# Two re-ordered stretches in ScalarE's work list of a causal self attention: keys kept between query copies, exponentials between key copies

## The chip, the cores and the metric

One core of one Trainium2 chip runs the whole program. The metric is the device time of one execution in microseconds (us); the time given for a kernel is the median of its runs. A profiled execution gives the trace from which the rows below are taken.

## The reference

The program is one decoder layer in float32 on x of 8 x 512 x 512: a causal self attention with 16 heads of 32 columns and an extra "moving average" branch, then a cross attention, then a gated feed-forward layer. Only the first is touched:

```python
qk = x @ w_attn.T + b_attn
q, k = jnp.split(qk, 2, axis=-1)
q, k, v = (_heads(q), _heads(k), _heads(x))
scores = jnp.einsum('bhqd,bhkd->bhqk', q, k) * scale
scores = jnp.where(causal, scores, -jnp.inf)
y_ar = jnp.einsum('bhqk,bhkd->bhqd', jax.nn.softmax(scores, axis=-1), v)
...
ka = jax.nn.sigmoid(k2 * scale * 0.02)
ma = jnp.einsum('bhqd,bhkd->bhqk', qa, ka)
y_ma = jnp.einsum('bhqk,bhkd->bhqd', ma, e)
out = merge(y_ar) @ w_proj.T + b_proj + (merge(y_ma) @ w_proj.T + b_proj)
```

## The kernel before

The self attention works on 8 batch elements b with 4 groups g of 4 heads each, 32 groups in all; a group is written here as b.g (3.2 is the third group of the fourth element). Each engine has its own list of instructions, in the order in which the functions are called in its `batch` function; semaphores tie the lists together. Within the list of group b.g, ScalarE exponentiates the scores of that group and, between these, prepares the queries and keys of the **next** group, whose row maxima TensorE and VectorE find in the second half of the same group.

Products are made in split precision: a value is held as a high part (fp32r) and a low part, stacked in the tiles `qs` and `ks`. For one group ScalarE and its neighbours do this:

- TensorE turns the row maxima (`turn_max`, L491; the group's start in this document), then projects the next group's keys (`project(..., "k")`, L421 to L423, 12 matmuls), scores keys 0 and 1, turns `ka`, and projects "k2" (12 matmuls). The PSUM tile `p_work` has two banks that are used in turn: "k2" goes into the bank of "k", so it waits until `keep_k` has read that bank.
- ScalarE copies the turned maxima (`keep_max`, L774), keeps the next queries with their bias (`keep_q`, L711, PSUM to `q_all`), and copies the four heads of `q_all` (32 partitions each) into `qs` (`high_q`, L727). It keeps the next keys (`keep_k`, L717, PSUM to a slot of `ka`) and copies their four heads into `ks` (`high_k`, L727). `exps` (L759) are twelve exponentials; 0 to 3 belong to the first key tile, one for each head.
- VectorE subtracts each high part from what was kept (`low_q`, `low_k`, L876).
- SyncE waits for all four copies of a stack and then issues a DMA that repeats the high parts in another block of the same tile (`twice`, L265: 256 KB, queries first, then keys). Around them it issues the maxima (L275), in g = 0 the next element's rows ahead of them (L294), in g = 2 four stores behind them (L284).
- TensorE may start key scores n when exponential n - 2 is made (L458). `values(b, g, 0)` (L504) waits for GpSimd's triangle mask (L337, L339), which waits for exponential 3. The next group's first `query_scores` (L479) waits for `q_lo`, `k_lo`, `q_twice` and `k_twice` (L469 to L472), and everything later on TensorE stands behind it.

ScalarE's order before is in L797 to L813: `keep_max`, `keep_q`, four `high_q`, `keep_k`, exponentials 0 and 1, `keep_ka`, four `high_k`, exponentials 2 to 5, `make_ka`.

Of the kernel before, what the change touches and what calls it, by code (L numbers as in the profile page):

```python
# [56 lines left out]
def self_attention(nc, x, w_attn, b_attn, w_k2, b_k2, w_proj, b_proj, x1):  # L57
# [18 lines left out]
    with stack:  # L76
# [110 lines left out]
        def use(b, g, name):  # L187

            if isinstance(b, int):
                n = USE[(b, g, name)]  # L190
                return n % 2, n // 2
            n = USE[(2, g, name)] - 2 * PER_ELEMENT
            return n % 2, b * (PER_ELEMENT // 2) + n // 2
# [26 lines left out]
        def before(b, g):  # L220
            return (b, g - 1) if g else (b - 1, GROUPS - 1)

        def later(b, c):
            return (b, c) if c < GROUPS else (b + 1, c - GROUPS)
# [14 lines left out]
        with nc.Block() as block:  # L239
# [441 lines left out]
            def _(act):  # L681
# [5 lines left out]
                def high_x(b, k, place):  # L687
                    filled(act, place)
                    act.activation(xh[:, k, :], p_work[:, place[0], :], ACT.Copy).then_inc(s["xh_made"], 1)

                def high_proj(k):
                    place = use(0, 0, PROJ_TURNS[k])
                    filled(act, place)
                    act.activation(wh["proj"][:, k, :], p_work[:, place[0], :], ACT.Copy).then_inc(s["proj_hi"], 1)

                def make_ka(b, c):

                    place = use_group(b, c, "k2")
                    filled(act, place)
                    at_least(act, s["k_lo"], GROUPS * b + c)  # L700
                    act.activation(ka[:, c % KA_RING, :], p_work[:, place[0], :], ACT.Tanh, scale=0.5 * SLOPE * ATT_SCALE,
                                   bias=bk2_c[:, c:c + 1]).then_inc(work_read[place[0]], 1)
                    taken(act, place)
                    act.activation(ka[:, c % KA_RING, :], ka[:, c % KA_RING, :], ACT.Copy, scale=0.5 * ATT_SCALE, bias=0.5 * ATT_SCALE)\
                        .then_inc(s["ka_made"], 1)

                def keep_q(b, c):
                    t, place = GROUPS * b + c, use_group(b, c, "q")
                    filled(act, place)
                    at_least(act, s["qa_made"], t)  # L710
                    act.activation(q_all[:, :], p_work[:, place[0], :], ACT.Identity, bias=bq_c[:, c:c + 1])\  # L711
                        .then_inc(work_read[place[0]], 1)

                def keep_k(b, c):
                    place = use_group(b, c, "k")
                    filled(act, place)
                    act.activation(ka[:, (c + 1) % KA_RING, :], p_work[:, place[0], :], ACT.Identity, bias=bk_c[:, c:c + 1])\  # L717
                        .then_inc(work_read[place[0]], 1)

                def high_stack(stacked, kept, name, b, c, made, heads):  # L720

                    t, slot = GROUPS * b + c, c % SLOTS
                    taken(act, use_group(b, c, name))
                    at_least(act, s["key_scores"], NS * (t - 1))
                    for h in heads:
                        fr = slice(h * HEAD, (h + 1) * HEAD)
                        act.activation(stacked[0:HEAD, slot, h, :], kept[fr, :], ACT.Copy).then_inc(s[made], 1)  # L727

                def high_q(b, c, *heads):
                    high_stack(qs, q_all, "q", b, c, "q_hi", heads)  # L730

                def high_k(b, c, *heads):
                    high_stack(ks, ka[:, (c + 1) % KA_RING, :], "k", b, c, "k_hi", heads)

                def keep_ka(b, c, at):
                    place = use(*at, "ka")
                    filled(act, place)
                    act.activation(ka_rows[:, :, :], p_work[:, place[0], 0:(TT - 1) * P].rearrange("p (j d) -> p j d", j=TT - 1), ACT.Copy)\
                        .then_inc(work_read[place[0]], 1)

                def keep_far(b, c, at):
                    place = use(*at, "far")
                    filled(act, place)
                    blocks = p_work[:, place[0], 0:(TT - 1) * P].rearrange("p (j d) -> p j d", j=TT - 1)
                    for h in range(GROUP):
                        fr = slice(h * HEAD, (h + 1) * HEAD)
                        kept = act.activation(state[fr, :, fr], blocks[fr, :, fr], ACT.Copy)
                    kept.then_inc(work_read[place[0]], 1)

                def exponentials(b, g, n):  # L750
                    t = GROUPS * b + g
                    kt, heads = K_STEPS[n]
                    act.wait_ge(s["key_scores"], NS * t + n + 1)
                    if not first_of(t) or kt >= 2:
                        act.wait_ge(s["pv_done"], TT * t + kt - 1)
                    start = min(kt * P, SEQ - WIDE)
                    width = SEQ - start
                    src = p_key[:, n % 2, 0:len(heads) * width].rearrange("p (h q) -> p h q", q=width)[:, :, kt * P - start:width]
                    act.activation(probs(kt, slice(heads[0], heads[-1] + 1), kt * P, SEQ), src, ACT.Exp, scale=ATT_SCALE)\  # L759
                        .then_inc(s["exp_made"], 1)  # L760

                def high_z(b, g):
                    if g == 0 and not first_of(b):
                        filled(act, use(b, 1, OUTS[TT - 1]))
                    act.wait_ge(s["z_made"], GROUPS * b + g + 1)
                    act.activation(zh[:, g, :], y[:, :], ACT.Copy).then_inc(s["zh_made"], 1)  # L766

                def keep_max(b, c):

                    t = GROUPS * b + c  # L770
                    act.wait_ge(s["max_turned"], t + 1)
                    if not first_of(t):
                        act.wait_ge(max_placed[(c - 1) % SLOTS], DMA * fills(b, c - 1))
                    act.activation(negmax_t[:, :], p_query[0:GROUP * TT, 0, 0:P], ACT.Copy).then_inc(s["max_kept"], 1)  # L774
# [12 lines left out]
                def batch(b, first, last):  # L787
                    for g in range(GROUPS):
                        after = not last or g < GROUPS - 1
                        some = not (first and g == 0)  # L790
                        at, prev, next_ = (b, g), before(b, g), later(b, g + 1)

                        def exps(*steps):
                            for n in steps:
                                exponentials(b, g, n)

                        keep_max(b, g)  # L797
                        if after:
                            keep_q(*next_)
                            high_q(*next_, 0, 1, 2, 3)  # L800
                            keep_k(*next_)
                        exps(0, 1)
                        if some:
                            keep_ka(*prev, at)
                        if after:
                            high_k(*next_, 0, 1, 2, 3)
                        exps(2, 3, 4, 5)
                        if after:
                            make_ka(*next_)
                        exps(6, 7)  # L810
                        if some:
                            keep_far(*prev, at)
                        exps(8, 9, 10, 11)  # L813
                        if g == 0 and first:
                            for k in range(KT):
                                high_proj(k)
                        if g == 2 and not last:
                            for k in range(KT):
                                high_x(b + 1, k, use(b, 2, X_TURNS[k]))
                        if some:  # L820
                            high_z(*prev)

                elements(act, batch)
                tail, end = (BATCH - 1, GROUPS - 1), (BATCH, 0)
                keep_ka(*tail, end)
# [1474 lines left out]
```

## Time and profile before

| | us |
|---|---|
| median of 3 runs (2919.45 to 2926.48) | 2919.59 |
| the profiled execution, whole time | 2916.41 |
| its span, first to last instruction | 2914.7 |
| of that, self attention from the first group's start to the last group's end | 1105.14 |

Mean granted TensorE clock over the span: 0.969 of 2.4 GHz. TensorE is busy for 90% of the span, VectorE for 64%, ScalarE for 43%, GpSimd for 10%. In the timeline view each line is a run of like instructions on one engine: start, length, engine, line, what is written and read, their number, and in brackets the idle time ahead of it and what ended that. A length covers all instructions of the line.

### The profile page before, as it was taken

What the parts mean: (1) busy time and instruction counts of PE and PEld (TensorE: products, weight loads), DVE (VectorE), ACT (ScalarE), POOL (GpSimd) and SP (SyncE); (2) the same over time, 40 slices, a digit from 0 to 9 for tenths busy, and PEclk for the clock granted to TensorE, in tenths of its full rate; (3) what the DMA queues carried; (4) which work ended last, traced back from release to release, by engine and by line L of the source; (5) the groups of instructions that cost most, each with busy time, mean ns of one, the idle gap of its engine ahead of it and who ended that gap; (6) DMA issues with size and microseconds to landing.
All of it is one profiled execution on the core that took longest, in us unless ns stands there. A gap on an engine that the chain in (4) does not pass through costs nothing. (4 is left out here: it accounts for less than half of the span.)

```text
span 2914.7 us, 43042 instructions
## 1 busy us (share of the span) xinstructions
PE 2637.0 (90%) x15344; PEld 1747.3 (60%) x15344; DVE 1856.9 (64%) x2680; ACT 1241.3 (43%) x2216; POOL 305.1 (10%) x465
## 2 busy tenths in 40 slices
PE   7989999999999997688989989898989689999999
PEld 5666666666666664444545545454555278888887
DVE  5776667676666764566877787877777363333332
ACT  4454444444444533245555455555555232222221
POOL 1111212121111111101010000001010000000000
PEclk8999999999999998799999999999999899999999
DMA  3111111111111111311111111111111230010000
GB/s 120 30 52 41 48 45 45 44 45 44 45 45 45 45 30 37 123 44 34 55 55 62 44 51 44 51 44 47 47 47 27 78 117 29 29 33 29 32 33 19
DMA packets 62726, 140.93 MB, mean 48 GB/s; under 512 B 9352, under 2 KB 10376, under 8 KB 57480
## 3 DMA queue, kind: packets, MB, share of 16 engines
q1 hardware_dynamic: 62592, 138.97, 16.1%
q8 instruction: 105, 1.72, 0.2%
q14 instruction: 29, 0.24, 0.0%
HBM read 71.05 MB, written 25.17 MB: 33 GB/s over the span
## 5 line engine op out<-in xcount | busy, mean ns | idle before, releaser
L1802 DVE TENSOR_REDUCE xa_negmax<-xa_p_query 128x1 f32<-128x512 f32 x512 | 343.1, 687 | 177.0 <-PE xa_p_query L1462 171.3
L1647 ACT ACTIVATE xa_prob<-xa_p_key,xa_m_scale 128x512 f32<-128x512 f32 x512 | 335.6, 686 | 186.4 <-PE xa_p_key L1448 180.8
L904 DVE TENSOR_REDUCE sa_negmax<-sa_p_query 128x1 f32<-128x384 f32 (+3 forms) x384 | 226.7, 599 | 219.0 <-PE sa_p_query L487 218.0
L1448 PE MATMUL xa_p_key<-xa_qs,xa_ks 98*128 98x512 f32 x512 | 208.3, 438 | 51.4 <-ACT xa_prob L1647 48.5
L1462 PE MATMUL xa_p_query<-xa_ks,xa_qs 97*128 97x512 f32 x512 | 227.4, 449 | 29.2 <-DVE xa_negmax L1802 26.3
L1462 PEld LDWEIGHTS xa_p_query<-xa_ks,xa_qs 97*128 97x128 f32 x512 | 97.2, 191 | 188.0 <-DVE xa_negmax L1802 146.1
L2232 DVE SCALAR_TENSOR_TENSOR ff_h<-ff_pu,ff_silu 128x512 f32<-128x512 f32 x96 | 66.4, 691 | 210.0 <-ACT ff_silu L2154 209.7
L1448 PEld LDWEIGHTS xa_p_key<-xa_qs,xa_ks 98*128 98x128 f32 x512 | 96.1, 194 | 152.7 <-ACT xa_prob L1647 126.2
L2154 ACT ACTIVATE ff_silu<-ff_pg 128x512 f32<-128x512 f32 x96 | 57.3, 597 | 293.5 <-PE ff_pu L2104 293.5
L479 PE MATMUL sa_p_query<-sa_ks,sa_qs 96*128 96x256 f32 (+2 forms) x512 | 167.7, 371 | 5.9 <-issue 2.2
L461 PE MATMUL sa_p_key<-sa_qs,sa_ks 97*128 97x256 f32 (+2 forms) x512 | 139.0, 363 | 18.2 <-ACT sa_prob_even L759 11.3
L2117 PE MATMUL ff_pd<-ff_wd,ff_hh 128*128 128x512 f32 x384 | 154.4, 402 | 0.0
L2104 PE MATMUL ff_pu<-ff_xh,ff_wu 128*128 128x512 f32 x384 | 152.5, 397 | 0.0
L2104 PE MATMUL ff_pg<-ff_xh,ff_wg 128*128 128x512 f32 x384 | 152.5, 397 | 0.0
L1479 PE MATMUL xa_p_out<-xa_prob,xa_v 128*32 128x512 f32 x1024 | 141.4, 624 | 11.9 <-DVE xa_y L1812 4.1
L2104 PE MATMUL ff_pg<-ff_xl,ff_wg 128*128 128x512 f32 x384 | 152.1, 396 | 0.0
L2104 PE MATMUL ff_pu<-ff_xl,ff_wu 128*128 128x512 f32 x384 | 152.0, 396 | 0.0
L2117 PE MATMUL ff_pd<-ff_wd,ff_hl 128*128 128x512 f32 x384 | 151.4, 394 | 0.0
L1485 PE MATMUL xa_p_sum<-xa_prob,xa_ones 128*32 128x512 f32 x1024 | 146.6, 647 | 0.0
L461 PEld LDWEIGHTS sa_p_key<-sa_qs,sa_ks 97*128 97x128 f32 x512 | 80.3, 191 | 94.8 <-issue 55.0
L766 ACT ACTIVATE sa_zh<-sa_y 128x512 fp32r<-128x512 f32 x32 | 20.2, 632 | 269.8 <-DVE sa_y L936 269.8
L421 PE MATMUL sa_p_work<-sa_xh,sa_w_k_hi 128*128 128x512 f32 x256 | 106.8, 417 | 18.8 <-ACT sa_ka L717 18.2
(225 smaller groups left out, 5800.9 us busy)
## 6 DMA issues: line engine op xcount, KB each, us to landing
sa_rows<-in_x SPq DMA_DIRECT2D x8, 1024.0 KB, 6.7
sa_qs<-sa_qs SPq DMA_DIRECT2D x32, 256.0 KB, 2.9
sa_ks<-sa_ks SPq DMA_DIRECT2D x32, 256.0 KB, 2.9
sa_res<-in_x SPq DMA_DIRECT2D x8, 1024.0 KB, 5.4
x<-sa_res SPq DMA_DIRECT2D x32, 256.0 KB, 3.3
xa_rows<-x SPq DMA_DIRECT2D x8, 1024.0 KB, 5.6
xa_v_next<-in_ctx SPq DMA_DIRECT2D x8, 1024.0 KB, 5.4
xa_qs<-xa_qs SPq DMA_DIRECT2D x32, 256.0 KB, 2.9
```

The costliest lines, as they stand in the source:

```text
L421: pe.matmul(out, lhs_hi(k), rhs_hi(k), start=(k == 0), stop=False)
L461: mm = pe.matmul(p_key[:, n % 2, i * WIDE:i * WIDE + SEQ - start], ks[0:ROWS, slot, h, kt * P:(kt + 1) * P], qs[0:ROWS, slot, h, start:SEQ ...
L479: pe.matmul(out, qs[0:MAX_ROW, slot, h, qt * P:(qt + 1) * P], ks[0:MAX_ROW, slot, h, 0:stop], start=(i == 0), stop=False, skip_group_check ...
L904: dve.tensor_reduce(dst, src, AX_X, ALU.max, negate=True).then_inc(s["max_made"], 1)
L1448: pe.matmul(p_key[:, n % 2, :], ks[0:ROWS, slot, h, kt * P:(kt + 1) * P], qs[0:ROWS, slot, h, :], start=True, stop=True).then_inc(s["key_s ...
L1462: pe.matmul(p_query[:, n % 2, :], qs[0:MAX_ROW, slot, h, qt * P:(qt + 1) * P], ks[0:MAX_ROW, slot, h, :], start=True, stop=True).then_inc( ...
L1479: pe.matmul(p_out[h * HEAD:(h + 1) * HEAD, :], v[:, kt, g * P + h * HEAD:g * P + (h + 1) * HEAD], prob[:, (GROUP * kt + h) % P_RING, :], s ...
L1485: mm = pe.matmul(p_sum[h * HEAD:(h + 1) * HEAD, :], ones[:, :], prob[:, (GROUP * kt + h) % P_RING, :], start=(kt == 0), stop=(kt == TT - 1))
L1647: act.activation(prob[:, n % P_RING, :], p_key[:, n % 2, :], ACT.Exp, scale=m_scale[:, 0:1]).then_inc(s["exp_made"], 1)
L1802: dve.tensor_reduce(negmax[:, h, qt:qt + 1], p_query[:, n % 2, :], AX_X, ALU.max, negate=True)\
L2104: mm = pe.matmul(bank[:, m % 2, :], w[:, k, m * P:(m + 1) * P], part[:, k, :], start=(k == 0 and part is xh), stop=(k == KT - 1 and part i ...
L2117: mm = pe.matmul(pd[:, t % 2, :], part[:, m, t * P:(t + 1) * P], wd[:, m, :], start=(m == 0 and part is hh), stop=(m == HT - 1 and part is ...
```

## The change

ScalarE's list in the group loop is put in another order; no instruction is added or taken away, and no other engine's list changes. `keep_k` moves ahead of the third query copy. Exponential 0 stands between the third and the fourth query copy, exponential 1 behind the fourth. Exponential 2 stands between the second and the third key copy, exponential 3 between the third and the fourth. `high_q` and `high_k` are called three times each in place of once, and each call begins with its two waits (L723, L724), so these are repeated.

```diff
                         if after:
                             keep_q(*next_)
-                            high_q(*next_, 0, 1, 2, 3)
+                            high_q(*next_, 0, 1)
                             keep_k(*next_)
-                        exps(0, 1)
+                            high_q(*next_, 2)
+                        exps(0)
+                        if after:
+                            high_q(*next_, 3)
+                        exps(1)
                         if some:
                             keep_ka(*prev, at)
                         if after:
-                            high_k(*next_, 0, 1, 2, 3)
-                        exps(2, 3, 4, 5)
+                            high_k(*next_, 0, 1)
+                        exps(2)
+                        if after:
+                            high_k(*next_, 2)
+                        exps(3)
+                        if after:
+                            high_k(*next_, 3)
+                        exps(4, 5)
                         if after:
                             make_ka(*next_)
```

## Rows read from the trace of the kernel before

**Rows 1.** The page's part 1, busy time of each engine over the span
```profile
PE 2637.0 (90%) x15344; PEld 1747.3 (60%) x15344; DVE 1856.9 (64%) x2680; ACT 1241.3 (43%) x2216; POOL 305.1 (10%) x465
```
**Rows 2.** Timeline of TensorE in group 3.2, which starts at 529.93
```profile
532.56 0.39 PE L423 MATMUL sa_p_work<-sa_xh,sa_w_k_lo 128*128 128x512 f32 x1
...
534.54 0.50 PE L421 MATMUL sa_p_work<-sa_xh,sa_w_k_hi 128*128 128x512 f32 x1 [0.79 <-ACT sa_ka L717]
...
538.82 0.92 PE L461 MATMUL sa_p_key<-sa_qs,sa_ks 97*128 97x384 f32 x2 [0.33 <-ACT sa_prob_even L759]
540.51 1.06 PE L504 MATMUL sa_p_out<-sa_prob_even,sa_v 128*32 128x512 f32 x8 [0.77 <-POOL sa_prob_even L339]
...
542.82 0.41 PE L479 MATMUL sa_p_query<-sa_ks,sa_qs 96*128 96x256 f32 x2
```
**Rows 3.** Timeline of ScalarE in group 3.2
```profile
531.18 2.59 ACT L727 ACTIVATE sa_qs<-sa_q_all 32x512 fp32r<-32x512 f32 x4
533.80 0.69 ACT L717 ACTIVATE sa_ka<-sa_p_work,sa_bk_c 128x512 f32<-128x512 f32 x1
534.38 1.08 ACT L759 ACTIVATE sa_prob_even<-sa_p_key 128x512 f32<-128x512 f32 x2
535.34 0.50 ACT L738 ACTIVATE sa_ka_rows<-sa_p_work 128x384 f32<-128x384 f32 x1
535.71 2.58 ACT L727 ACTIVATE sa_ks<-sa_ka 32x512 fp32r<-32x512 f32 x4
538.20 1.05 ACT L759 ACTIVATE sa_prob_even<-sa_p_key 128x512 f32<-128x512 f32 x2
539.30 0.97 ACT L759 ACTIVATE sa_prob_odd<-sa_p_key 128x384 f32<-128x384 f32 x2
540.29 0.69 ACT L701 ACTIVATE sa_ka<-sa_p_work,sa_bk_c 128x512 f32<-128x512 f32 x1
```
**Rows 4.** Timeline of SyncE's queue in group 3.2: the key repeat
```profile
538.32 0.51 SPq L265 DMA_DIRECT2D sa_ks<-sa_ks  x1
```
**Rows 5.** DMA issues of group 3.2: number, size, us from issue to landing
```profile
sa_ks<-sa_ks SPq DMA_DIRECT2D x1, 256.0 KB, 3.3
```
**Rows 6.** Group 3.1, from 487.95: SyncE's issue of the key repeat
```profile
496.42 0.52 SPq L265 DMA_DIRECT2D sa_ks<-sa_ks  x1
```
**Rows 7.** Group 3.1: DMA issues, us from issue to landing
```profile
sa_ks<-sa_ks SPq DMA_DIRECT2D x1, 256.0 KB, 2.9
```
**Rows 8.** Group 3.1: timeline of TensorE, first query scores
```profile
500.85 0.41 PE L479 MATMUL sa_p_query<-sa_ks,sa_qs 96*128 96x256 f32 x2
```
**Rows 9.** Group 3.0, from 455.71: SyncE's issue of the key repeat
```profile
464.20 0.51 SPq L265 DMA_DIRECT2D sa_ks<-sa_ks  x1
```
**Rows 10.** Group 3.0: DMA issues, us from issue to landing
```profile
sa_ks<-sa_ks SPq DMA_DIRECT2D x1, 256.0 KB, 5.5
```
**Rows 11.** Group 3.0: timeline of TensorE, first query scores
```profile
469.77 0.48 PE L479 MATMUL sa_p_query<-sa_ks,sa_qs 96*128 96x256 f32 x2 [0.90 <-issue]
```
**Rows 12.** Group 0.0, from 51.46: timeline of ScalarE
```profile
55.84 0.69 ACT L717 ACTIVATE sa_ka<-sa_p_work,sa_bk_c 128x512 f32<-128x512 f32 x1 [0.51 <-PE sa_p_work L423]
56.43 1.08 ACT L759 ACTIVATE sa_prob_even<-sa_p_key 128x512 f32<-128x512 f32 x2
57.38 2.57 ACT L727 ACTIVATE sa_ks<-sa_ka 32x512 fp32r<-32x512 f32 x4
```
**Rows 13.** Timeline of ScalarE in the cross attention
```profile
1328.98 1.14 ACT L1638 ACTIVATE xa_yh<-xa_y 128x512 fp32r<-128x512 f32 x2
1330.02 1.29 ACT L1647 ACTIVATE xa_prob<-xa_p_key,xa_m_scale 128x512 f32<-128x512 f32 x2
```
**Rows 14.** Timeline of TensorE in group 7.1, from 1046.82
```profile
1057.40 1.56 PE L504 MATMUL sa_p_out<-sa_prob_even,sa_v 128*32 128x512 f32 x8 [0.84 <-POOL sa_prob_even L339]
...
1061.35 0.41 PE L479 MATMUL sa_p_query<-sa_ks,sa_qs 96*128 96x256 f32 x2
```
**Rows 15.** Busy time by stretch in group 7.1; third number from the end: granted clock
```profile
1057.84:1061.25 3.41, 3.41 (x18) 1.08 (x11) 0.00 (x0) 0.62 (x1) 0.00 (x0) 0.50 0.00 0
```

## The prediction

> **What bounds the kernel now.** I read the page's part 1 first: TensorE is busy for 90% of the span, ScalarE for 43% [rows 1], so an edit of ScalarE's order is worth only what TensorE waits for ScalarE, or will wait. Then TensorE's timeline in one steady group, 3.2 [rows 2], for its gaps between the group's start (529.93) and the next group's first query scores (542.82). There are three: 0.79 us ahead of the "k2" projection, until ScalarE has kept the keys; 0.33 ahead of key scores 4, until exponential 2; 0.77 ahead of the first value product, until GpSimd has masked what exponential 3 wrote. They come to 1.89 us a group, and the pattern returns in nearly all of the 31 groups that prepare a next one. The change aims at all three. Behind 542.82 TensorE has next to no idle time, so the start of those query scores, called q0 below, carries the rest of the group one for one.
>
> ScalarE's timeline [rows 3] shows why the gaps cannot be treated one by one: from 531.18 to past 540.29 its lines follow each other without a bracket. In that stretch ScalarE is itself the bound. Last, SyncE's queue [rows 4]: at 538.32, just when the last key copy ends (535.71 + 2.58 = 538.29), the repeat of the keys is issued, and it lands 3.3 us later [rows 5], at 541.62. q0 needs it. It has 1.2 us to spare in 3.2. In g = 1 and g = 3 it lands at 496.42 + 2.9 = 499.32 for a q0 at 500.85, 1.5 us to spare [rows 6 to 8]. In g = 0 it has none: 464.20 + 5.5 = 469.70, q0 at 469.77 [rows 9 to 11].
>
> **The change part by part**, in the times of group 3.2.
>
> *Keys kept earlier.* Copies take 0.65 us each from start to start (four in 2.59) [rows 3]. After two of them ScalarE is free at 532.46, but the key projection ends at 532.56 + 0.39 = 532.95 [rows 2]. So ScalarE now waits about 0.5 us for TensorE, as it does in group 0.0, where the same line waits 0.51 [rows 12]. The keys are kept at 533.68 in place of 534.49; the gap of 0.79 closes.
>
> *Joins.* What two neighbouring ScalarE lines cost depends on how they join. An exponential starts 0.09 before the copy ahead of it ends (538.20 against 538.29), the first key copy starts 0.13 before the end of what stands ahead (535.71 against 535.84). But the four copies of a stack add 0.02 between them, and `make_ka` starts 0.02 after an exponential's end (540.29 against 540.27) [rows 3]. In the cross attention two copies and an exponential that all read from partition 0 overlap by 0.10 (1330.02 against 1330.12) [rows 13]. All joins that I looked at fit one reading: a line that reads SBUF from another partition than the last line that read SBUF begins only when the one ahead has ended. By that reading the third and fourth query copies, all four key copies and nothing else in the new order start without overlap. The trace of before has no copy of heads 1 to 3 behind an exponential; the first head's copy behind one overlaps by 0.13 (57.38 against 57.51) [rows 12]. So each of these joins costs between -0.13 and +0.02; I take +0.02, the value of every copy of those heads so far, and keep the other end as a rival.
>
> *Exponential 3.* It has one key copy less ahead of it (-0.65), the wait of 0.5 and about 0.14 of lost overlap more: it ends at 539.23 against 539.25 (538.20 + 1.05) [rows 3]. So the gap ahead of the first value product stays almost whole. GpSimd's mask may gain a little, since it will find a pause between VectorE's subtractions; values then start at 540.2 to 540.5 (540.51 before), and TensorE would be ready for q0 2.31 us later (542.82 - 540.51) [rows 2], at 542.5 to 542.8.
>
> *The last key copy.* It pays the wait (+0.50), the two exponentials that now stand ahead of it (two of 0.57, less their overlap: +0.96) and the lost overlap (+0.14): 1.60 us later, at 539.89. SyncE's repeat is queued behind exactly this. In 3.2 it lands at 539.92 + 3.3 = 543.2, and q0 follows about 0.1 after, near 543.35, **0.53 later than before**. The wait of TensorE has not gone; it has moved to q0, and query scores, near products and the second value product all stand behind it. In g = 1 and 3 the shift is 1.5 to 1.6 against 1.5 to spare: +0.1. In g = 0 the repeat stands behind a megabyte of rows and the query repeat in the same queues; a plain repeat needs 2.9 us [rows 7], so the later issue (465.8) could land at 468.7, ahead of today's 469.70. I take +0.1 there, with 0 and 1.6 as ends. VectorE's last key subtraction follows the copy and ends near 540.6, long before q0. The four extra pairs of waits cost nothing while ScalarE's queue runs ahead under lines of 0.5 to 0.7 us; today's boundary between `keep_ka` and the key copies shows no gap at all [rows 3].
>
> *Sum of the waits.* g = 2: 7 groups x 0.53 = 3.7; 15 groups of g = 1 and 3 x 0.1 = 1.5; g = 0: 7 x 0.1 = 0.7; the first group, where keys come late already [rows 12] and two query copies now follow them: 0 to 2.4, I take 1.5. Together 7.4 us.
>
> *The clock.* TensorE's idle time ahead of the first value product gets longer in one place. Turning `y` ends 0.8 earlier; key scores 4 then wait for exponential 2 (538.10), key scores 5 for exponential 3, which has a copy ahead of it now, and the values for the mask: about 0.45 + 0.7 + 0.4 = 1.6 us around two short products, against 0.33 + 0.77 = 1.1 today [rows 2]. In group 7.1, after a wait of 0.84 at the same place, the granted clock was 0.50, that is 1.2 GHz, from 1057.84 to 1061.25, and from the first value product to q0 it took 1061.35 - 1057.40 = 3.95 us in place of 2.31 [rows 14, 15, 2]: 1.64 us more. Two of the 31 groups show this now. With more idle time I expect it in more of them. Some of the 1.64 falls into the wait for the repeat (0.45 us in g = 1 and 3, 0.8 in g = 2, over 1 in g = 0), so I price one at 0.9. How many there will be no row tells; I take ten, 9 us, less the two of today (about 3): +6. Ends: -3 (none) and +25 (all).
>
> *Total.* 2916.41 + 7.4 + 6 = 2929.8 against the profiled execution, whose span is 2914.7. The median of the runs lies 3.2 above that execution, so I forecast **2933**.
>
> **The rivals.** *The joins overlap (faster).* If copies placed behind exponentials overlap like the first head's does, five joins save 0.15 each, and the last key copy ends near 539.2, 0.9 later than now. The repeat then lands 0.6 us ahead of the old q0 in g = 1 and 3 and 0.15 in g = 2, and TensorE, whose exponential 3 comes 0.55 earlier, can use it: 15 x 0.6 + 7 x 0.15, less 1 in the first group, is 9 us less: 2910.5. It decides from where the last key copy ends less than 1.45 us later than now in g = 1 and 3, 1.1 in g = 2. For it speaks the one row of group 0.0 [rows 12]; against it every copy of heads 1 to 3. The Trainium skill, page "ScalarE: Activation LUTs", section "What ACT_TABLE_LOAD costs", states that back-to-back activations overlap by about 93 ns, without exception for these copies; by that rule this rival would be the outcome. The trace agrees for exponentials (0.09) and disagrees for the copies of one stack (+0.02) [rows 3].
>
> *Half of that.* If some of the five joins overlap, odd groups gain 0.3, g = 2 loses 0.2, the first group loses 1: 2919.6 - 4.5 + 1.4 + 1 = 2917.5, no change.
>
> *The waits alone.* The clock falls no more often than now, or less: 2919.6 + 7.4 - (0 to 3) = 2924 to 2927.
>
> *The key repeat in g = 0 carries its whole delay:* 7 x 1.5 more than I counted, 2943.5. Against it speaks that it is not its issue that makes it late there.
>
> *It does not do what it says* in one sense is part of the forecast: keys can't be kept before they are projected, so half of the gain in ScalarE's order is spent waiting.
>
> **How the numbers follow.** Forecast 0.45, repeat in g = 0 0.08, waits alone 0.20, half 0.13, overlap 0.14. About 0.3% (8.8 us) is what a measurement of this kernel can tell from no change. Over that: nine tenths of the forecast, all of the g = 0 case, a quarter of the waits alone: 0.54. Faster by more: four fifths of the overlap case, 0.11. The rest, 0.35, is within. The range leaves out most of the overlap case below and a clock that falls in almost every group above: 2914 to 2945.
>
> **What would show it.** In the changed kernel's trace of a g = 2 group: ScalarE idle about 0.5 ahead of `keep_k`, until L423; no idle time on TensorE ahead of "k2"; the last key copy at about +9.95 from the group's start (8.36 now), the repeat landing at +13.3, and TensorE idle ahead of q0 until that landing. Copies of heads 2 and 3 starting before the exponential ahead of them ends would prove the joins wrong. Stretches of 0.50 granted clock should stand behind first value products, more than two of them. The forecast is wrong if q0 is still released by TensorE's own order.

## The result, and the profile after

The changed kernel takes **2950.72 us** (median of four runs, 2948.54 to 2951.69), the kernel before 2920.24 in runs beside it: ratio 1.0099, 95% interval 1.0081 to 1.0116. It is slower, as forecast, but by 30 us in place of 13, and the time lies 5.7 us above the range. The profiled execution took 2948.54 us with a span of 2946.8.

Part 1 of its page, which answers to [rows 1]:

```profile
PE 2668.5 (91%) x15344; PEld 1752.8 (59%) x15344; DVE 1855.9 (63%) x2680; ACT 1239.1 (42%) x2216; POOL 296.9 (10%) x465
```

TensorE has the same 15344 instructions and is busy 31.5 us longer; but for its own weight loads (+5.5 us) nothing else is. The stretch view of self attention shows the reason. It runs from the turn of the maxima of group 0.0 to that of 7.3; the columns are start and end, length, busy time of TensorE, its weight loads, VectorE, ScalarE and GpSimd, then the mean granted clock of TensorE, DMA share and GB/s. The kernel before:

```profile
51.46:1120.60 1069.14, 983.39 (x7438) 679.29 (x7438) 740.51 (x1080) 489.33 (x987) 173.95 (x343) 1.00 0.17 46
```

The kernel after:

```profile
49.48:1157.70 1108.22, 1018.67 (x7437) 688.47 (x7438) 740.90 (x1080) 486.81 (x987) 166.14 (x343) 0.96 0.16 44
```

Self attention is 39.1 us longer: 35.3 us of it are busy time of TensorE on the same instructions, 3.8 idle time. The stages around it give 7 back (cross attention 3.9, the start 2.0, the stretch from the last group to the cross attention 1.2). Such shifts are not the change's: cross attention, whose code is the same in all kernels here, takes 1140 to 1152 us in the executions profiled. The clock fell from 1.00 to 0.96. Summed over the record of the granted clock, TensorE stood at 0.50 (1.2 GHz) for 6.8 us of self attention before and for 78.5 us after. Below, "lowered time" is this sum; a stretch that began ahead of the first group is left out of it (2.9 us of one lie in that group before and after), but the first group is counted among those with lowered time. Lowered time and sums by group are read from one profiled execution of each kernel.

One group of 3.2's kind with the full clock, as read before. Timeline of TensorE in 3.2, which now starts at 544.48, answering to [rows 2]:

```profile
548.28 0.50 PE L421 MATMUL sa_p_work<-sa_xh,sa_w_k_hi 128*128 128x512 f32 x1
...
552.70 0.44 PE L461 MATMUL sa_p_key<-sa_qs,sa_ks 97*128 97x384 f32 x1 [0.49 <-ACT sa_prob_even L759]
553.83 0.44 PE L461 MATMUL sa_p_key<-sa_qs,sa_ks 97*128 97x384 f32 x1 [0.69 <-ACT sa_prob_even L759]
554.70 1.07 PE L504 MATMUL sa_p_out<-sa_prob_even,sa_v 128*32 128x512 f32 x8 [0.43 <-POOL sa_prob_even L339]
...
557.87 0.47 PE L479 MATMUL sa_p_query<-sa_ks,sa_qs 96*128 96x256 f32 x2 [0.70 <-issue]
```

ScalarE in the same group, answering to [rows 3]:

```profile
547.53 0.69 ACT L717 ACTIVATE sa_ka<-sa_p_work,sa_bk_c 128x512 f32<-128x512 f32 x1 [0.52 <-PE sa_p_work L423]
548.25 0.63 ACT L727 ACTIVATE sa_qs<-sa_q_all 32x512 fp32r<-32x512 f32 x1
548.78 0.57 ACT L759 ACTIVATE sa_prob_even<-sa_p_key 128x512 f32<-128x512 f32 x1
549.38 0.63 ACT L727 ACTIVATE sa_qs<-sa_q_all 32x512 fp32r<-32x512 f32 x1
549.92 0.57 ACT L759 ACTIVATE sa_prob_even<-sa_p_key 128x512 f32<-128x512 f32 x1
...
553.20 0.57 ACT L759 ACTIVATE sa_prob_even<-sa_p_key 128x512 f32<-128x512 f32 x1
553.80 0.63 ACT L727 ACTIVATE sa_ks<-sa_ka 32x512 fp32r<-32x512 f32 x1
```

SyncE's queue in the same group, answering to [rows 4]:

```profile
554.45 0.51 SPq L265 DMA_DIRECT2D sa_ks<-sa_ks  x1
```

and the DMA issues there (us from issue to landing last), answering to [rows 5]:

```profile
sa_ks<-sa_ks SPq DMA_DIRECT2D x1, 256.0 KB, 3.3
```

The gap ahead of k2 is gone (548.28 carries no bracket); the wait for the keys has moved to ScalarE (0.52), and TensorE idles ahead of key scores 4, key scores 5, the values and q0: 0.49 + 0.69 + 0.43 + 0.70 = 2.31 us within 5.7, where before it was 1.89 within 6.8. q0 comes 13.39 after the group's start (12.89 before).

3.2 has the full clock. Most groups have not. Group 2.2, from 397.88, in TensorE's timeline:

```profile
411.34 0.48 PE L479 MATMUL sa_p_query<-sa_ks,sa_qs 96*128 96x256 f32 x2 [0.76 <-issue]
...
415.16 1.51 PE L504 MATMUL sa_p_out<-sa_prob_odd,sa_v 128*32 128x384 f32 x8
416.44 1.40 PE L504 MATMUL sa_p_sum<-sa_prob_odd,sa_ones 128*32 128x384 f32 x8
```

and three stretches in the view by stretch, the first of this group, the others of 2.3:

```profile
414.21:417.61 3.40, 3.40 (x22) 1.33 (x20) 0.47 (x2) 0.96 (x4) 0.91 (x2) 0.50 0.69 196
444.93:448.33 3.40, 3.40 (x16) 0.57 (x16) 1.11 (x2) 1.72 (x4) 0.00 (x0) 0.50 0.39 82
451.76:455.16 3.40, 3.40 (x22) 1.73 (x22) 0.68 (x2) 0.96 (x4) 0.69 (x2) 0.50 0.00 0
```

TensorE never idles in them; it does the same work at 0.50. The first and the third lie behind q0, on the path that carries the rest of the group. Of the 31 groups, the 20 with lowered time are 38.6 us longer than before, the other 11 together 0.5. By the place in the group: from the group's start to q0 the 31 groups are together 15.7 us longer, behind q0 23.4. Eight of the 23 lowered stretches lie ahead of q0, fifteen behind it, and these fifteen cost 1.57 us each (23.6 us in the 14 groups that have them). Of the eight, 4.2, from 690.32, shows one whose cost is in part absorbed: its q0 needs no wait for the repeat and comes at 14.17, in place of 12.89 before and 13.39 in 3.2 at full clock (TensorE's timeline):

```profile
704.49 0.40 PE L479 MATMUL sa_p_query<-sa_ks,sa_qs 96*128 96x256 f32 x2
```

By their number g in the batch: g = 0 is 1.3 us longer in all, g = 1 6.2, g = 2 13.1, g = 3 18.5. Four groups of g = 3 carry something more. There the key repeat lands late and q0 waits for it, as in 3.3 (TensorE's timeline):

```profile
594.24 0.48 PE L479 MATMUL sa_p_query<-sa_ks,sa_qs 96*128 96x256 f32 x2 [1.96 <-issue]
```

In the DMA view of 579.5 to 594.3 (packets, MB and share of a queue; then size and us from issue to landing):

```profile
q8 instruction: 1, 0.02, 0.8%
...
sa_ks<-sa_ks SPq DMA_DIRECT2D x1, 256.0 KB, 4.6
```

A fetch of code, one packet of 16 KB, was on one of the 16 DMA engines for 0.8% of 16 x 14.8 us = 1.9 us, and the key repeat took 4.6 in place of 2.9 [rows 7]. In 4.3, where the queue of instructions has no packet, it took 2.9. TensorE had the full clock up to q0 in 3.3, so the 1.80 us by which q0 comes later there than before are the late repeat's alone.

### The profile page after: what moved, and what is told of

It reads as the page before. It is cut to its first block and busy times, and to the rows that moved or that the text cites. A ratio compares the mean times of both kernels' runs of the same rounds, so it can differ in the third digit from the quotient of the medians.

```text
span 2946.8 us, 43162 instructions
## 1 busy us (share of the span) xinstructions
PE 2668.5 (91%) x15344; PEld 1752.8 (59%) x15344; DVE 1855.9 (63%) x2680; ACT 1239.1 (42%) x2216; POOL 296.9 (10%) x465
## 5 line engine op out<-in xcount | busy, mean ns | idle before, releaser
L759 ACT ACTIVATE sa_prob_even<-sa_p_key 128x512 f32<-128x512 f32 x192 | 107.8, 580 | 48.3 <-PE sa_p_key L461 48.3
```

## The experiments

**Theory A**: the loss is the lowered clock, which follows when the change gathers TensorE's idle time; **theory B**: it is the waits themselves, ScalarE's order and the later key repeat. The medians of the kernel before beside the runs were 2917.5 to 2919.2 us. All runs with unread products add work that nothing reads, in the form

```
+ def fill_in(n):
+     for _ in range(n):
+         pe.matmul(p_query[:, 1, :], wh["q"][:, 0, 0:P], wh["k"][:, 0, :], start=True, stop=True)
```

**e1: TensorE kept busy in the changed kernel.** `fill_in(2)` ahead of key scores 4, `fill_in(3)` ahead of 5, `fill_in(2)` ahead of the first values, `fill_in(1)` ahead of q0.

> The changed kernel, with eight more 128x128x512 products for each group on TensorE, written to a bank of p_query that is free there and read by nobody: two ahead of key scores 4, three ahead of key scores 5, two ahead of the first value product, one ahead of q0. They take some 0.23 us each and fit into idle time; no other engine's list changes. Theory A (the lower clock behind TensorE's idle time is the loss): the lowered stretches go from 21 to 3 or fewer, and about 25 us come back: 2920 to 2932 us, ratio to the kernel before 1.000 to 1.004. Theory B (the later key repeat and ScalarE's order are the loss, the clock only goes along): nothing comes back, 2948 to 2955 us, as the waits are the same.

2951.12 us, ratio to before 1.0124 (1.0097 to 1.0152): the expectation of theory A for the time (2920 to 2932) failed. Self attention alone, in the view by stretch of the profiled execution, went theory A's way, but less far than expected (six lowered stretches in place of three or fewer, 16.7 us back in place of 25):

```profile
51.79:1143.34 1091.55, 1046.15 (x7685) 718.23 (x7686) 740.80 (x1080) 487.20 (x987) 166.33 (x343) 0.99 0.17 45
```

TensorE's timeline at the end of group 1.3:

```profile
323.29 0.27 PE L495 MATMUL sa_p_query<-sa_ident,sa_negmax 128*16 128x128 f32 x1 [1.94 <-issue]
```

It is 16.7 us shorter than after, with 20.5 us of lowered time in place of 78.5. But at the end of four groups of g = 3 TensorE now stands 1.7 to 1.9 us for nothing that the profile shows, with two more instructions (weights and product) for each of some 250 products; that these are late to be brought in is a guess, no run shows it. And cross attention took 7.6 us more than in the execution after. So products are no free probe, and a control was due (e6).

**e2 and e3: one half of the change each.** e2 takes the keys' half, e3 the queries':

```
e2:  high_k(*next_, 0, 1); exps(2); high_k(*next_, 2); exps(3); high_k(*next_, 3); exps(4, 5)
e3:  high_q(*next_, 0, 1); keep_k(*next_); high_q(*next_, 2); exps(0); high_q(*next_, 3); exps(1)
```

> The kernel before with only the key half of the change: exponential 2 between the second and third key copy, 3 between the third and fourth; the queries in the old order. By ScalarE's joins exponential 3 ends at +8.7 from the group's start (9.3 to 9.4 before) and the last key copy at +9.3 to +9.4 (8.4). Theory A: the first value product starts at +9.9 (10.6), q0 at +12.4 in g = 1 and 3 (12.9) and +12.8 in g = 2, less idle time in one place, no more lowered stretches than before: 8 to 13 us faster, 2907 to 2912. Theory B (a later key repeat costs): the repeat is 0.95 later, so 0 to 8 us slower, 2920 to 2928.

2944.70 us, 1.0097 (1.0075 to 1.0118): slower, where theory A expected a gain, and outside theory B's 2920 to 2928 too. Key scores 2 stand behind k2, k2 still waits for the keys, and so exponential 2 waits (ScalarE's timeline of 3.2, from 540.66):

```profile
548.56 0.60 ACT L759 ACTIVATE sa_prob_even<-sa_p_key 128x512 f32<-128x512 f32 x1 [0.85 <-PE sa_p_key L461]
```

Self attention in the view by stretch:

```profile
51.01:1145.03 1094.02, 997.71 (x7438) 679.93 (x7438) 740.29 (x1080) 485.94 (x987) 166.16 (x343) 0.99 0.16 45
```

This is theory B's loss: 0.85 us of ScalarE, a later last key copy, q0 0.5 later in g = 1 and 3, 0.9 in g = 2. The 23 groups at full clock are 11.0 us longer in all. The other eight (23.9 us of lowered time) are 13.9 longer, so the clock has its part in e2 as well.

> The kernel before with only the query half: keys kept between the query copies, exponentials 0 and 1 around the fourth; key copies and exponentials 2 to 5 in the old order. By the joins the last key copy ends at +9.0, exponential 2 at +9.5, 3 at +9.95; q0 about 0.3 later than before, released by TensorE's own order, not by the repeat. Theory A: TensorE stands idle for 1.8 us in a row ahead of key scores 4, more than in the changed kernel, and most groups get a lowered stretch behind it: 2950 to 2970. Theory B: the waits alone, 22 groups at 0.3: 2924 to 2930.

2958.74 us, 1.015 (1.0123 to 1.0178), worse than both halves together. Here key scores 4 wait 1.81, all in one place, and the clock falls behind it in two groups of three (TensorE's timeline of 3.2):

```profile
554.83 1.17 PE L461 MATMUL sa_p_key<-sa_qs,sa_ks 97*128 97x384 f32 x2 [1.81 <-ACT sa_prob_even L759]
556.17 1.93 PE L504 MATMUL sa_p_out<-sa_prob_even,sa_v 128*32 128x512 f32 x8 [0.17 <-POOL sa_prob_even L339]
```

Self attention in the view by stretch:

```profile
48.15:1159.58 1111.43, 1015.34 (x7437) 689.31 (x7437) 739.14 (x1080) 493.42 (x987) 167.30 (x343) 0.96 0.16 44
```

The eight value products take 1.93 in place of 1.07. The 20 groups with lowered time (89.1 us) are 40.0 us longer, the 11 others 2.3.

**e4 and e5: the idle time moved, and nothing else.** e4 keeps the keys ahead of the last query copy only; e5 is e4 with `fill_in(3)` ahead of key scores 4:

```
-                            high_q(*next_, 0, 1, 2, 3)
+                            high_q(*next_, 0, 1, 2)
                             keep_k(*next_)
+                            high_q(*next_, 3)
```

> The kernel before with one swap: the keys are kept ahead of the last query copy, nothing else moves. ScalarE's times shift by 0.2 at most, the last key copy ends at +8.5 to +8.6, q0 stays at +12.9. Only TensorE's idle time moves: the 0.8 ahead of k2 goes, and the same 0.7 to 0.9 comes back ahead of key scores 4, next to the 0.8 ahead of the values. Theory A: 10 to 25 groups get a lowered stretch at about 1.6 each though no wait has grown: 2932 to 2960. Theory B: no change, 2918 to 2924.

2936.70 us, 1.0068 (1.0041 to 1.0096). TensorE's timeline of group 2.2, from 398.05:

```profile
407.09 0.92 PE L461 MATMUL sa_p_key<-sa_qs,sa_ks 97*128 97x384 f32 x2 [1.14 <-ACT sa_prob_even L759]
408.64 1.06 PE L504 MATMUL sa_p_out<-sa_prob_even,sa_v 128*32 128x512 f32 x8 [0.63 <-POOL sa_prob_even L339]
409.52 1.87 PE L504 MATMUL sa_p_sum<-sa_prob_even,sa_ones 128*32 128x512 f32 x8
...
412.13 0.63 PE L479 MATMUL sa_p_query<-sa_ks,sa_qs 96*128 96x256 f32 x2
```

Self attention in the view by stretch:

```profile
51.69:1143.30 1091.61, 1003.45 (x7437) 685.95 (x7437) 740.15 (x1080) 493.44 (x987) 171.46 (x343) 0.97 0.16 45
```

The gap of 0.79 ahead of k2 and the one of 0.33 ahead of key scores 4 have become one of 1.14; with the 0.63 ahead of the values that is 1.77 us in a group, no more than the 1.89 of before. In groups of g = 1 to 3 with the full clock, q0 is where it was, within 0.02 us: no wait on the path grew. Still 15 groups with lowered time (54.6 us) are 23.5 us longer, and the 16 others 1.0 shorter.

> The kernel before, with only the keys kept ahead of the last high part of the queries (in the earlier run this alone took 2936.70 us at 14 lowered stretches in self attention, while no wait of its undisturbed groups differed from before), and in each group three unread 128x128x512 products on TensorE ahead of key scores 4, where it idles 1.1 us since its wait for k2 is gone. The products are work added; nothing reads them. Theory A (the loss is the lowered clock behind idle that stands together): lowered stretches in self attention fall from 14 to 6 or fewer, and with some 1.65 us less for each the time falls to 2918 to 2928. Theory B (the loss is order on ScalarE, the key repeat or code): TensorE's fillers change nothing there, 2932 to 2944.

2918.39 us, **0.9998 (0.9984 to 1.0012)**: the whole loss of e4 is back, by work that nothing reads. TensorE's timeline of the same group, here from 388.31:

```profile
397.35 0.92 PE L461 MATMUL sa_p_key<-sa_qs,sa_ks 97*128 97x384 f32 x2 [0.43 <-ACT sa_prob_even L764]
398.89 1.07 PE L508 MATMUL sa_p_out<-sa_prob_even,sa_v 128*32 128x512 f32 x8 [0.62 <-POOL sa_prob_even L339]
399.78 1.04 PE L508 MATMUL sa_p_sum<-sa_prob_even,sa_ones 128*32 128x512 f32 x8
...
401.19 0.40 PE L479 MATMUL sa_p_query<-sa_ks,sa_qs 96*128 96x256 f32 x2
```

Self attention in the view by stretch:

```profile
49.34:1116.82 1067.48, 1001.34 (x7530) 691.71 (x7530) 739.91 (x1080) 493.52 (x987) 171.33 (x343) 1.00 0.17 46
```

Key scores 4 and the values start as far from the group's start as in e4 (9.04 and 10.58 us); the first thing that differs is the second half of the value products, 1.04 in place of 1.87, and q0 comes at 12.88 in place of 14.08 us. This settles that idle time in one place lowers the clock, and that the clock alone costs this. 3.4 us of lowered time are left.

**e6 and e8: what the products cost, and fewer of them.** e6 is the kernel before with three products ahead of k2, one ahead of key scores 4, three ahead of the first values, one ahead of q0. e8 is the changed kernel with `fill_in` of 1, 2 and 1 ahead of key scores 4, 5 and the first values.

> The kernel before with eight unread products in each group, as in the filled run of the changed kernel, but where its own idle lies: three ahead of k2 (0.79 us idle), one ahead of key scores 4 (0.33), three ahead of the first value product (0.77), one ahead of q0. The products are work added; nothing reads them. It is the control for the filled run of the changed kernel (2951.12 us): what the products cost or give by themselves. Theory A: before has two lowered stretches there, so there is next to nothing to win; the products lie in idle time, 2915 to 2925. If the products cost by themselves (more instructions to fetch on TensorE, five stalls of 1.7 to 1.9 us ahead of the turn of the maxima in the filled run's trace), 2928 to 2940, and the change against its own control costs less than against before.

2928.67 us, 1.0035 (1.0022 to 1.0048). One product stands over its idle time in each group (+0.24 us), and four groups of g = 3 end with a stall as in e1 (TensorE's timeline):

```profile
604.37 0.27 PE L495 MATMUL sa_p_query<-sa_ident,sa_negmax 128*16 128x128 f32 x1 [1.81 <-issue]
```

Self attention in the view by stretch:

```profile
51.03:1129.26 1078.23, 1036.28 (x7685) 720.46 (x7685) 739.51 (x1080) 490.33 (x987) 172.29 (x343) 0.99 0.17 46
```

So eight products cost some 9 us by themselves (1078.23 - 1069.14), and e1 is to be read against that.

> The changed kernel with four unread products in each group in place of the eight of the earlier filled run: one ahead of key scores 4, two ahead of key scores 5, one ahead of the first value product. The products are work added; nothing reads them. Theory A: between the changed kernel (22 lowered stretches) and the filled run (6): 8 to 16 lowered stretches, self attention some 8 to 12 us shorter than in the changed kernel, 2936 to 2946; with fewer instructions than eight products bring, the stalls of 1.7 to 1.9 us ahead of the turn of the maxima are fewer than five. Theory B: no change in self attention, 2948 to 2954.

2945.97 us, 1.0088 (1.0061 to 1.0114); the intervals of e8 and of the changed kernel overlap. In the profiled execution self attention is 1096.33 us, 11.9 shorter than after, with 44.4 us of lowered time, and TensorE's stalls of e1 are gone. That execution took 2951.48, as cross attention took 1151.35 us in it (1139.92 after). Why cross attention is long there, and in the executions of e1, e9 and e12, stays open.

**e7: the order with the smallest waits.** e4, and of the key copies only the last behind exponentials 2 and 3:

```
...
+                            high_k(*next_, 0, 1, 2)
+                        exps(2, 3)
...
+                            high_k(*next_, 3)
+                        exps(4, 5)
```

> The change's waits made as small as the trace allows: keys kept ahead of the last high part of the queries only, and of the key copies only the last goes behind exponentials 2 and 3, so that it stands in the time in which exponential 4 waits for key scores 4. By waits alone: exponential 5 ends some 0.3 us earlier than before, the last key copy ends some 1.1 us later than before and not 1.6, the key repeat lands at about 12.4 us of the group (12.85 where it takes 3.4), and the first query scores of the next group start 0 to 0.4 us earlier than before: 2906 to 2918. By the lowered clock (theory A): k2's gap is gone as in the third, the idle stands together ahead of key scores 4 and 5, 10 to 15 lowered stretches come at 1.65 us each, less the 0 to 8 us won: 2918 to 2936.

2926.31 us, 1.0024 (1.0009 to 1.0038). Both halves of the expectation show. In eleven of the fifteen groups of g = 1 and 3 q0 starts 0.30 to 0.34 us earlier than before, as 12.58 in 3.3, from 572.13 (TensorE's timeline below). In three (0.1, 2.3 and 4.3) it starts 0.6 to 1.4 later, as the key repeat took 3.4 to 4.6 us there; the fifteenth is 7.1, which had a lowered stretch before.

```profile
584.71 0.47 PE L479 MATMUL sa_p_query<-sa_ks,sa_qs 96*128 96x256 f32 x2 [0.22 <-issue]
```

Self attention in the view by stretch:

```profile
49.31:1133.58 1084.27, 1004.60 (x7438) 683.62 (x7438) 744.78 (x1080) 486.45 (x987) 169.38 (x343) 0.98 0.16 45
```

The 17 groups at full clock gain 3.6 us (1.9 of it in 7.1, whose lowered stretch is gone); the 14 with lowered time (44.4 us in all) lose 18.7.

**e9, e10 and e11: e7 with its idle time filled.** One product ahead of key scores 4 and two ahead of the first values, and ahead of q0 one (e9), none (e10), or three in g = 0 and 2 and one in the others (e11).

> The kernel with only the last key copy behind exponentials 2 and 3 (2926.31 us, 13 lowered stretches in self attention; its 17 undisturbed groups together 3.6 us shorter than before), and in each group four unread products of 128x128x512 where its trace shows TensorE idle: one ahead of key scores 4 (0.48 us idle), two ahead of the first value product (0.58), one ahead of q0 (0.2 to 0.6). The products are work added; nothing reads them. Theory A: the lowered stretches fall from 13 to 5 or fewer, at 1.65 us each some 13 us come back, and the kernel stands at 2908 to 2917, a little under before; a collision of the key repeat with a code fetch (1.4 us in two groups) may stay. Theory B: as without products, 2922 to 2930.

2917.08 us, 1.0002 (0.9988 to 1.0016), at the upper end of theory A's range; 20.5 us of lowered time. The profiled execution was the longest of twelve, 2930.07, with 1151.73 in cross attention.

> The same with three products: one ahead of key scores 4 and two ahead of the first value product, none ahead of q0, where the idle of 0.55 us in one group of four stays. The products are work added; nothing reads them. Theory A: the lowered stretches behind q0 of that group (four of its eight groups had one) come back in part: 3 to 9 lowered stretches, 2912 to 2922. If the product ahead of q0 stands on the path where the repeat lands early, this one is the faster of the two by some 3 us instead. Theory B: 2922 to 2930.

2921.51 us, 1.0004 (0.9990 to 1.0018); 27.3 us of lowered time.

> The kernel with the last key copy alone behind exponentials 2 and 3 and four unread products (2917.08 us; six lowered stretches in its trace, all in groups 0 and 2 of a batch, behind q0), with three products in place of one ahead of q0 in groups 0 and 2, where 0.55 us and more of idle is left there, and one as before in groups 1 and 3. The products are work added; nothing reads them. Theory A: three to five of the lowered stretches go, 5 to 8 us: 2908 to 2914, ahead of the kernel before; in group 2, three products (0.7 us) may stand 0.15 us over its idle. Theory B: no change, 2914 to 2921.

2915.56 us, **0.9992 (0.9978 to 1.0007)**. TensorE's timeline of 3.2, from 530.06:

```profile
542.96 0.47 PE L479 MATMUL sa_p_query<-sa_ks,sa_qs 96*128 96x256 f32 x2
```

Self attention in the view by stretch:

```profile
50.55:1116.65 1066.10, 1020.48 (x7594) 702.00 (x7594) 744.69 (x1080) 486.02 (x987) 170.36 (x343) 1.00 0.17 46
```

No idle time is left ahead of q0 there, 3.4 us of lowered time are left in all, and self attention is 3.0 us shorter than before. The five lowered stretches that theory A gave up are gone, but the time lies above its 2908 to 2914 and within theory B's 2914 to 2921. It is the best order found, about 1.1% under the changed kernel (0.9992 / 1.0099), but it cannot be told from the kernel before.

**e12: e7 in groups 1 and 3 only**, without products; groups 0 and 2 keep the order of before.

> No products: the keys kept early and the last key copy behind exponentials 2 and 3 in groups 1 and 3 alone, where this made the undisturbed groups 0.25 us shorter; groups 0 and 2 in the order of the kernel before. By waits alone: some 15 groups at 0.25, 3 to 4 us less than before, 2914 to 2916, less than one lowered stretch (1.65 us) of each two gained is enough to lose it. Theory A: group 3 idles together ahead of key scores 4 and the first value product, two to five lowered stretches and one or two late key repeats at 1.4 us: 2914 to 2926.

2919.13 us, 0.9999 (0.9987 to 1.0012). The 25 groups at full clock gain 5.7 us (1.9 of it in 7.1, where before had a lowered stretch), the six with lowered time (17.1 us) lose 5.9: the gain and the cost of five lowered stretches cancel.

Taken together, where the waits grew by some 6 us at most and no more than five products stand in a group, the loss in most runs follows the lowered time: in self attention -3.0 us at 3.4 (e11), -1.7 at 3.4 (e5), 0.2 at 17 (e12), 4.0 at 20 (e9), 6.0 at 27 (e10), 15.1 at 44 (e7), 22.5 at 55 (e4), 39.1 at 78 (after), 42.3 at 89 (e3). The changed kernel with products lies above this line, by 27.2 us at 44 (e8) and 22.4 at 20 (e1): its waits stay, and the products cost something themselves (some 9 us for eight, by e6), so filling its idle time gave only a part of the loss back. What proves the clock's part is e4 against e5. Theory B holds for a large part of e2, and for a small part of the change.

## Why the prediction was wrong

- **Keys kept earlier: right.** The wait is 0.52 (0.5), the keys are kept at +3.05 us (547.53 - 544.48; predicted until +3.75, measured 3.74), and the gap ahead of k2 is closed.
- **Joins: right, the rival fell.** Copies behind exponentials start 0.03 after their end by the rows (549.38 against 548.78 + 0.57), the exponential behind a copy 0.09 before its end. By the rule of the Trainium skill (page "ScalarE: Activation LUTs", section "What ACT_TABLE_LOAD costs") each of these joins would have overlapped by some 93 ns; the trace agrees for the exponentials only.
- **Exponential 3 and the values: right.** Its end is at +9.29 (9.30), the first value product at +10.22 (10.27 to 10.57).
- **Last key copy and repeat: right in g = 2.** End +9.95 (9.95), landing +13.3, q0 +13.39 (13.42). In g = 1 and 3 with full clock and a repeat of 2.9 us q0 moved by 0.1 (0.1).
- **g = 0: wrong in sign.** I took +0.1. The later repeat took less time, as in 6.0, 2.9 us in place of 5.1, and the groups of g = 0 at full clock gained up to 0.7 us.
- **Sum of the waits: too high, not too low.** By the full-clock groups, 8 x 0.6 for g = 2 (the sum had seven of its eight groups), 8 x 0.2 and 7 x 0.1 for g = 1 and 3, about 7 x -0.4 for g = 0 and 1.2 in the first group make some 5.5 us, against 7.4.
- **The clock: the step that failed.** The idle time around key scores 4 and 5 came out as forecast (0.49 + 0.69 + 0.43 = 1.61; predicted 1.6). What it costs did not: "I price one at 0.9", "I take ten" were both too small, so the term of +6 us was. There were 21 stretches more ((78.5 - 6.8) / 3.41), not eight net. The price of 0.9 sets part of the 1.64 of [rows 14, 15] against the wait for the repeat, which takes for granted that the stretch lies ahead of q0. Where it does, that was right: q0 of 4.2, with a stretch ahead of it, comes 1.28 us later than before, where 3.2 and 5.2 without one come 0.51 and 0.55 later, so 0.75 is left of 1.64. But the new idle time ahead of q0 is followed by stretches of its own: of the 78.5 us only 27 lie ahead of q0, 51 behind it, where nothing absorbs them. 3.1, at full clock up to q0 and lowered behind it, takes 43.75 us where 2.1 takes 42.17: 1.6 for one stretch, near the 1.64. All fifteen together cost 23.6 us; this alone is four times the term of +6.
- **The rest of the 39.1 us.** The 15.7 us ahead of q0 hold the waits (some 5.5 us), the eight stretches there, in part absorbed, less the two of before (7.1 alone gains 1.4), and the late key repeats below; how much is whose cannot be told where they fall together. The Trainium skill, page "TensorE: Matmul & The Clock Gate", section "Terms", puts the penalty at half of the time spent at half clock; by that the estimate for the clock is (78.5 - 6.8) / 2 = 36 us. Behind q0 the trace comes near it, 23.6 us for 51 us of lowered time; ahead of q0 less is left.
- **The upper end.** With "+25 (all)" the forecast's own sum is 2916.41 + 7.4 + 25 + 3.2 = 2952, above the measured time. The range stopped at 2945, as it left out a clock that falls in almost every group. It fell in 19 of 31, in some of them twice, and that was enough at the full price.
- **Not seen at all:** the key repeat, issued 1.5 us later, meets a fetch of code in four groups of g = 3 (4.4 to 4.8 us in place of 2.9); before, the packet came at +12.5 to +12.7 in these groups, after the landing at +11.4. These four groups are 15 us of the 39: q0 is 1.6 to 1.9 us late in each (7.0 together, with a lowered stretch ahead of it in three), and 8.1 lie behind q0, in five lowered stretches. That the packet of code delays the repeat rests on the two views beside each other; no run took it away.

That the wait moves to q0 and that the clock falls oftener was as forecast; where the clock falls and what it then costs was not. Three rivals (overlap, half, waits alone) expected less. The one that expected more, 2943.5, rested on g = 0, which got shorter at full clock.

## What to carry to other kernels

Ask of an edit not only how much idle time it leaves on TensorE, but how close together it puts it: two gaps of 0.8 and 0.3 us, four us apart, cost only themselves, and the same 1.1 us in one place cost up to 1.6 more in every second group. Price a lowered stretch in full unless it is certain that a wait behind it on TensorE absorbs it, and look for idle time that the edit puts ahead of work with no slack. Where idle time must stand, a few unread products in it can hold the clock, but each adds instructions (eight in a group cost some 9 us by themselves in e6), and they are worth at most what the clock costs.

## What was not expected of the hardware

- In the kernel before, 1.89 us of idle time in each group lowered the clock in two of the 30 groups behind the first; 2.31 us closer together did so in 19, 1.81 us in a single place (e3) in 19 as well.
- A packet of code of 16 KB was on one DMA engine for 1.0 to 1.9 us in the four groups with a late key repeat, and the repeat landed 1.5 to 1.9 us later than its usual 2.9. The Trainium skill, page "DMA: Bandwidth & Descriptors", section "Queues, rings and completion order", states that a DMA engine drains a whole packet of one queue before it turns to the next. The trace agrees in 3.3 (1.9 us of code, 1.7 us late), but not in 0.1, where a packet of 1.1 us falls into the same transfer and it took 3.0 us.
- Eight more products in a group went with stalls of TensorE of 1.7 to 2.1 us at the ends of four groups in e1 and in e6; with four (e8, e9) there were none. What TensorE waits for there stays open.
